# A gated graph network: a step's two quads taken apart on PE and VectorE, and ScalarE widening counts three units ahead instead of six

**Trace summary.** The page is one execution under the profiler, slowest core; times in us unless marked ns, Lnnn a source line. Parts: engine busy times, 40 slices in busy tenths (PEclk is TensorE's granted clock), DMA queues, the critical chain, the costliest instruction groups (busy, mean ns, idle before and its releaser), DMA issues.

```text
span 4349.0 us, 76481 instructions
## 1 busy us (share of the span) xinstructions
PE 3251.7 (75%) x24940; PEld 2776.8 (64%) x24941; DVE 2735.5 (63%) x7740; ACT 2592.2 (60%) x3881; POOL 3185.3 (73%) x3230
## 2 busy tenths in 40 slices
PE   6277777777777678786778788877767877887875
PEld 4155555555555567775777777777757767777774
DVE  7456555565656566665666666666656766666663
ACT  5156655565656566665666666666645656665662
POOL 4777777777777777736777777777667777777776
PEclk8588888888888889888989889898878998989997
DMA  8388888888888977787777877787966777777774
GB/s 270 108 236 230 229 230 234 228 234 225 236 225 235 286 262 248 259 251 232 245 249 254 267 237 257 253 267 231 301 204 228 257 240 256 240 247 244 254 241 131
DMA packets 782768, 1039.47 MB, mean 239 GB/s; under 512 B 91560, under 2 KB 656936, under 8 KB 782376
## 3 DMA queue, kind: packets, MB, share of 16 engines
q1 hardware_dynamic: 515064, 645.79, 45.2%
q0 software_dynamic: 152064, 311.63, 25.4%
q10 hardware_dynamic: 115248, 77.10, 5.6%
HBM read 783.68 MB, written 250.48 MB: 238 GB/s over the span
## 4 chain that ended last, share of the span: by engine, by line
POOL 68%; issue 21%; PE 4%; DMA 4%; DVE 1%; ACT 1%; POOLq 0%; DVEq 0%; ACTq 0%; SPq 0%
POOL ring_region L549 68%; DMA ring_region<-messages,edge_src 4%; PE psum L841 1%; PE psum L808 1%; PE psum L739 1%; PE psum L732 0%; PE psum L749 0%; PE psum L796 0%; DVE aggT L944 0%; ACT wide_counts L666 0%; PE psum L823 0%; DMA states<-temps 0%; DMA messages_region<-in_x 0%; PE psum L766 0%; PE psum L768 0%
## 5 line engine op out<-in xcount | busy, mean ns | idle before, releaser
L549 POOL DMA_INDIRECT ring_region<-messages,edge_src x3168 | 3131.2, 988 | 1072.4 <-issue 955.2
L666 ACT CAST wide_counts<-messages_region 128x864 fp32r<-128x864 f16 (+1 forms) x1596 | 1540.5, 1031 | 430.8 <-PE psum L841 410.7
L841 PE MATMUL psum<-wide_counts,message_halves 128*128 128x432 f32 x7448 | 1655.5, 382 | 0.5 <-DVE message_halves L1257 0.5
L841 PEld LDWEIGHTS psum<-wide_counts,message_halves 128*128 128x128 f32 x7448 | 1484.7, 201 | 88.1 <-ACT wide_counts L666 1.3
L808 PE MATMUL psum<-onehot,ring_region 128*128 128x36 bf16 x9504 | 316.6, 183 | 874.7 <-DMA ring_region<-messages,edge_src 867.2
L808 PEld LDWEIGHTS psum<-onehot,ring_region 128*128 128x128 bf16 x9504 | 284.3, 100 | 973.3 <-issue 964.6
L689 ACT CAST messages_region<-psum 128x504 f16<-128x504 f32 x1344 | 682.5, 611 | 199.8 <-PE psum L823 176.6
L1257 DVE TENSOR_TENSOR message_halves<-messages_region,message_halves 128x256 fp32r<-128x256 f32 (+1 forms) x1596 | 751.5, 471 | 55.0
L823 PE MATMUL psum<-messages_region 128*128 128x238 bf16 (+2 forms) x5376 | 718.8, 291 | 57.8 <-ACT messages_region L689 43.9
L1255 DVE CAST message_halves<-messages_region 128x256 fp32r<-128x256 f32 (+1 forms) x1596 | 616.1, 386 | 158.1 <-PE psum L841 155.7
L823 PEld LDWEIGHTS psum<-messages_region 128*128 128x128 bf16 x5376 | 516.5, 108 | 243.3 <-issue 50.5
(11 more groups left out here) (103 smaller groups left out, 1655.9 us busy)
## 6 DMA issues: line engine op xcount, KB each, us to landing
messages_region<-counts SPq DMA_DIRECT2D x532, 768.0 KB
counts<-messages_region SPq DMA_DIRECT2D x1344, 128.0 KB
ring_region<-messages,edge_src POOLq DMA_INDIRECT x3168
messages<-pieces_out ACTq DMA_DIRECT2D x98, 192.0 KB
messages_region<-plain SPq DMA_DIRECT2D x21, 896.0 KB, 9.2
temps<-states ACTq DMA_DIRECT2D x98, 128.0 KB
states<-temps ACTq DMA_DIRECT2D x98, 128.0 KB
plain<-temps ACTq DMA_DIRECT2D x98, 128.0 KB
```

What stands on the lines that cost most here:

```text
L549: nc.gpsimd.indirect_dma_start(out=rows[:, n % RING, h * QC + c, :], out_offset=None, in_=messages[layer], in_offset=bass.IndirectOffsetOn ...
L666: nc.scalar.copy(wide_counts[:, v % UBUF, :, cols], stage[v % ABUF][:, :, cols]).then_inc(s_wide, 1)
L841: mm = nc.tensor.matmul(psum[:, 6 + kg % 2, 0:DQ * W], halves[:, v % UBUF, b % HB, half * P:(half + 1) * P], wide_counts[:, v % UBUF, :, c ...
```

**Timings so far.**

| | before |
|---|---|
| median of three runs | 4355.9 us (4350.48 to 4358.45) |
| profiled execution: time, span | 4350.66 us, 4349.0 us |
| busy: PE, VectorE, ScalarE, GpSimd | 75%, 63%, 60%, 73% of the span |
| granted TensorE clock, mean | 0.869 of full speed |
| chain that ended last: GpSimd, issue | 68%, 21% |
| PE idle before the gathered sums (L808), released by the gathers' DMA | 867.2 us |

**Reference program.**

```python
h = jnp.maximum(layernorm(x), 0.0) @ lin_w.T + lin_b
for i in range(3):
    m = h @ weight[i]
    agg = jax.ops.segment_sum(m[src], dst, num_segments=12500)
    gi = agg @ w_ih.T + b_ih;  gh = h @ w_hh.T + b_hh      # split in r, z, n
    r = sigmoid(ir + hr);  z = sigmoid(iz + hz);  n = tanh(inn + r * hn)
    h = (1.0 - z) * n + z * h
return x + h
```

**Modification.** Each of a step's two quads gets its own semaphore for its gathers, its own count of sums, and one PSUM bank instead of a half of one of two alternating banks. PE sums quad 0, does messages and gates, then half of the step's counting rounds and dense blocks, then quad 1, then the other half. VectorE adds quad 0 at the start of its step and quad 1 between the two halves of its splits. GpSimd's ring slot is free when both quads of the step four before are summed. ScalarE's `widen(w)` is placed after unit w-3 and waits for it, not for w-6; the buffers stay as they are.

```diff
+PACE = 3
-    def units_and_sums(blocks_at, ahead):
+    def units_and_sums(blocks_at, ahead, back=UBUF * UN):
...
-            where = done[w - UBUF * UN] if w >= UBUF * UN else (0, TURN - 1)
+            where = done[w - back] if w >= back else (0, TURN - 1)
...
-        def window(n, q):
-            return psum[:, 4 + n % 2, q * W:(q + 1) * W]
+        def window(q):
+            return psum[:, 4 + q, 0:W]
...
                     if n >= RING:
-                        pool.wait_ge(s_sum, n + 1 - RING)
+                        pool.wait_ge(s_sum, 2 * (n + 1 - RING))
...
-                            ).then_inc(s_rows[n % RING], 16)
+                            ).then_inc(s_rows[n % RING][h], 16)
...
-                unit_used(act, w - UBUF * UN)
+                unit_used(act, w - PACE)
...
-                    layer_steps(layer, TILES_AT[layer], units_and_sums(AHEAD, True)[0])
+                    layer_steps(layer, TILES_AT[layer], units_and_sums(AHEAD, True, PACE)[0])
...
-            def rows_ready(n):
+            def rows_ready(n, h):
                 pe.wait_ge(s_oh, n + 1)
-                if n >= 2:
-                    pe.wait_ge(s_add, 2 * (n - 1))
-                pe.wait_ge(s_rows[n % RING], 16 * 2 * QC * (n // RING + 1))
+                if n:
+                    pe.wait_ge(s_add, 2 * n - 1 + h)
+                pe.wait_ge(s_rows[n % RING][h], 16 * QC * (n // RING + 1))
...
+            def quad_sums(n, h):
+                rows_ready(n, h)
+                for i in range(h * QC, (h + 1) * QC):
+                    sum_chunk(n, i)
...
-                        rows_ready(n)
-                        for i in range(2 * QC):
-                            sum_chunk(n, i)
+                        quad_sums(n, 0)
                     if s - 2 in tiles_at:
                         next_messages(layer, tiles_at[s - 2])
                     if s in tiles_at:
                         gate_products(layer, tiles_at[s], s, summed, wide is not None)
-                    if s < STEPS[layer] and layer == 0:
-                        for r in range(rounds_by(s), rounds_by(s + 1)):
-                            count_round(r)
-                    for d in blocks_at.get((layer, s), ()):
+                    rounds = range(rounds_by(s), rounds_by(s + 1)) if s < STEPS[layer] and layer == 0 else range(0)
+                    blocks_now = blocks_at.get((layer, s), range(0))
+                    for r in rounds[:len(rounds) // 2]:
+                        count_round(r)
+                    for d in blocks_now[:len(blocks_now) // 2]:
+                        dense_block(d)
+                    if s < STEPS[layer]:
+                        quad_sums(n, 1)
+                    for r in rounds[len(rounds) // 2:]:
+                        count_round(r)
+                    for d in blocks_now[len(blocks_now) // 2:]:
                         dense_block(d)
...
-                        add_step(layer, s, n, summed)
+                        load_lows(layer, s)
+                        add_quad(layer, s, n, 0, summed)
...
-                    for w in units.get((layer, s), ()):
+                    mine = units.get((layer, s), [])
+                    for w in mine[:len(mine) // 2]:
+                        split(w)
+                    if s < STEPS[layer]:
+                        add_quad(layer, s, n, 1, summed)
+                    for w in mine[len(mine) // 2:]:
                         while ended and UN * SLICES * (ended[0] + 1) <= w - UBUF * UN:
                             add_superblock(layer, ended.pop(0), s)
                         split(w)
```

More of the change, by code:

```diff
@@ L361, in gated_graph_layers @@
         s_brz = sem("bias_rz_ready")
-        s_rows = [sem(f"rows_gathered_{r}") for r in range(RING)]
+        s_rows = [[sem(f"rows_gathered_{r}_quad_{h}") for h in range(2)] for r in range(RING)]
         s_started = sem("steps_started")
         s_oh = sem("onehot_ready")
-        s_sum = sem("step_summed")
+        s_sum = sem("quad_summed")
         s_add = sem("gathered_sums_added")
@@ L711, in _ @@
                 for layer in range(LAYERS):
-                    layer_steps(layer, TILES_LAST[layer], units_and_sums(BEHIND, False)[0])
+                    layer_steps(layer, TILES_LAST[layer], units_and_sums(BEHIND, False, PACE)[0])
             act.end_ifs()
@@ L807, in sum_chunk @@
                 for k in range(PIECES):
-                    mm = nc.tensor.matmul(window(n, h), rows[:, n % RING, i, k * P:(k + 1) * P],
+                    mm = nc.tensor.matmul(window(h), rows[:, n % RING, i, k * P:(k + 1) * P],
                                           onehot[:, n % 3, i, :], start=(c == 0 and k == 0),
                                           stop=(c == QC - 1 and k == PIECES - 1))
-                if i == 2 * QC - 1:
+                if c == QC - 1:
                     mm.then_inc(s_sum, 1)
+            def quad_sums(n, h):
+                rows_ready(n, h)
+                for i in range(h * QC, (h + 1) * QC):
+                    sum_chunk(n, i)
             def count_round(r):
@@ L1116, in make_onehot @@
                 if n >= 3:
-                    dve.wait_ge(s_sum, n - 2)
+                    dve.wait_ge(s_sum, 2 * (n - 2))
                 first = quads_of(layer, s)[0]
@@ L1124, in _, with load_lows @@
             lows = {}
-            def add_step(layer, s, n, summed):
+            def load_lows(layer, s):
                 first = quads_of(layer, s)[0]
@@ L1134, in add_step, with add_quad @@
                         lows[first + k] = value
-                dve.wait_ge(s_sum, n + 1)
-                if s == 0 and layer:
+            def add_quad(layer, s, n, h, summed):
+                dve.wait_ge(s_sum, 2 * n + h + 1)
+                if s == 0 and layer and h == 0:
                     dve.wait_ge(s_zero, NT * layer)
@@ L1139, in add_step @@
                     dve.wait_ge(s_dadd, dense_done(summed, layer, s))
[L1140 to L1144, removed]
+                cols = aggT[:, bass.ds(lows[quads_of(layer, s)[h]], W)]
+                if n or h:
+                    dve.wait_ge(s_add, 2 * n + h)
+                nc.vector.tensor_tensor(cols, cols, window(h), ALU.add).then_inc(s_add, 1)
             def add_superblock(layer, kg, s):
```

**Forecast.** GpSimd's gathers were taken to bound the kernel nearly everywhere. A gain of 8.8 us at the layer ends and program end, against 2 us for ScalarE's copies, made 7 us less: 4349 us, range 4325 to 4370.

**Effect.** The edit hardly moved the run time (+0.36%).

With the change the kernel takes 4372.34 us (median of 11 runs, 4363.33 to 4380.42) against 4353.85 us before (12 runs, 4349.4 to 4363.44): a ratio of 1.0036, with a 95% interval of 1.0026 to 1.0046, so 18.5 us slower. The profiled execution took 4372.9 us, its span is 4370.8 us.

What follows compares the result with a forecast made beforehand.

Steps and rivals of the forecast that it cites:

- gathers bound the kernel: Nearly everywhere, GpSimd's 3168 gathers at 988 ns and their issue time fill 4086 us of the span.
- PE's waits inside the layers: PE's idle time before the gathered sums, 867.2 us or 2.2 us a step, only changes its place; steps get no shorter.
- The gain at the ends: At the two layer ends and the program's end, less dense work and fewer sums on the chain save 8.8 us.
- half of the dense work: At the two layer ends, dense work moved ahead of quad 1 takes about 3.9 and 3.7 us off the chain.
- half of the sums: At both layer ends and the program's end, half of the last gathered sums, 0.4 us, leaves the chain three times.
- the price of the pace: Behind the last gather, with three units ready instead of six, PE may wait for a copy or two: 2 us lost.
- 10 ns more a gather: If VectorE and ScalarE work fell more against the 3168 gathers, this would cost 32 us, giving 4381 us.

**Why the prediction was wrong.**

It forecast 7 us less; the kernel took 18.5 us more. The main cause is ScalarE's pace of three units, by way of the two layer ends, where GpSimd stands still until the last message of the layer is stored. With the quads apart as in the change but copies six units ahead the kernel took 4353.58 us, the time of before within the interval (0.9992, 0.9981 to 1.0002); with the copies at three units ahead as the only change it took 4382.11 us, 1.0050 of before.

**That gathers bound the kernel was right.** GpSimd issues gather after gather, each about 990 ns and 0.30 us of issue, and with the change waits 10.4 us in all for a ring slot, 9.8 before. PE's waits inside the layers therefore cost nothing that could be measured, and this held further than it was argued: with six units ahead at the layer ends alone, PE still waited 83.5 us for copies, and the kernel took 4351.78 us.

**The gain at the ends was right in kind, and too small.** The prediction put it at 8.8 us: 3.9 and 3.7 us for half of the dense work, and 0.4 us three times for half of the sums. With the quads apart at six units the first stand of GpSimd went from 74.9 and 77.6 us (two profiles) to 70.5, the second from 32.5 and 33.4 to 28.6, and the end of the program from 21.7 and 22.5 to 16.2: 16 us less. Half of the dense work ahead of the last quad is only 2.0 and 2.5 us of it, by a run with this work put back behind the last quad. A piece of 5.9 us is at the end, where nothing dense is left and 0.4 us were forecast. In the old order VectorE blended the tile before only when both last quads were added, so PE stood until then:

```profile
4319.77 0.67 PE L777 MATMUL psum<-ident,temps 128*128 128x128 f32 x2
...
4331.76 0.88 PE L808 MATMUL psum<-onehot,ring_region 128*128 128x36 bf16 x24 [6.53 <-DMA ring_region<-messages,edge_src]
4334.60 0.69 PE L777 MATMUL psum<-ident,temps 128*128 128x128 f32 x2 [1.96 <-DVE temps L1201]
```

These are PE's instructions in the timeline of the kernel before (start us, us; in brackets the idle time ahead). The tile's transposition (L777) came 2.84 us after the start of the last sums; with the change it came 0.52 us after (4357.83 and 4358.35 us in the chain), since VectorE's blend now needs quad 0 alone. These are 2.3 us of the end's gain; what the rest is wasn't traced.

**The step that failed is the price of the pace.** The prediction put it at 2 us, a copy or two of 1.03 us. Between six and three units ahead, with the quads apart, the first layer end went from 70.5 to 86.5 us and the second from 28.6 to 36.0: 23.4 us in those profiles, and 4353.58 to 4372.34 us in the medians. The mistake was to price the copies for which PE waits, and not what stands ahead of them in ScalarE's order. ScalarE's instructions in the last steps behind layer 0's gathers, in the change (timeline; ACTq is a DMA issue):

```profile
1975.85 1.27 ACT L667 CAST wide_counts<-messages_region 128x1296 fp32r<-128x1296 f16 x1
1975.86 0.38 ACTq L656 DMA_DIRECT2D messages<-pieces_out  x1
1976.34 0.44 ACTq L637 DMA_DIRECT2D states<-temps  x1
...
1977.75 0.35 ACT L640 COPY temps<-psum 128x256 f32<-128x256 f32 x1
1983.26 0.37 ACT L642 CAST pieces_out<-psum 128x256 bf16<-128x256 f32 x1 [5.16 <-DMA messages<-pieces_out]
...
1984.69 0.40 ACT L650 CAST pieces_out<-temps 128x256 bf16<-128x256 f32 x1 [1.05 <-DVE temps L1178]
1985.00 3.77 ACT L667 CAST wide_counts<-messages_region 128x864 fp32r<-128x864 f16 x4
```

And PE in the same stretch:

```profile
1976.02 3.02 PE L847 MATMUL psum<-wide_counts,message_halves 128*128 128x432 f32 x14
1985.96 4.79 PE L847 MATMUL psum<-wide_counts,message_halves 128*128 128x432 f32 x14 [6.92 <-ACT wide_counts L667]
1990.58 0.60 PE L780 MATMUL psum<-wmsg,temps 128*128 128x128 f32 x4
```

Two stores, of one tile's messages (L656) and of the next one's state (L637), are issued behind the step's copies. The next tile's first piece (L642) waits for the one to land; VectorE's addition of the next state (L1213) waits for the other, 7.44 us on the chain, and the second piece (L650) waits for VectorE. The next copies stand behind that piece. PE has 14 products, 3.02 us, ready to bridge this, and stands for 6.92 us. The last copies of a step in turn wait for PE to use a unit, and the next store is behind them, so a late step makes the next one late. With six units ready PE ran 28 products without a stop there:

```profile
1952.19 5.88 PE L847 MATMUL psum<-wide_counts,message_halves 128*128 128x432 f32 x28
1957.91 0.61 PE L780 MATMUL psum<-wmsg,temps 128*128 128x128 f32 x4
1958.40 5.90 PE L847 MATMUL psum<-wide_counts,message_halves 128*128 128x432 f32 x28
1964.16 0.68 PE L780 MATMUL psum<-wmsg,temps 128*128 128x128 f32 x4
```

That is the change with six units ahead, in the same steps: the layer's last message product starts 59.5 us behind the end of the last gather, with three units 79.1 us. At this place all of the pace's cost is on the critical path, since GpSimd can't gather until the last message is stored. Around the second layer end PE waits 8.8 us for copies with three units, and not at all with six.

**The gathers grew as well, and the sum left them unchanged.** The prediction had named 10 ns more a gather as the way to a slower kernel. They took 4096.0 and 4096.4 us in two profiles of before, and 4107.5 with the change, 3.6 ns a gather; also 4108.5 with the quads apart at six units and 4107.1 with the pace alone. For the quads apart the medians bear this out: at six units the layer ends and the end of the program are 16 us shorter, but the kernel took 4353.58 us against 4356.37 for before, run beside it, so about 13 us went into something else. For the pace alone they don't decide it: its ends are 19 us longer and its median 25.7 us, with an interval of 15 to 29.

What made them grow stays open. VectorE's work beside them can do it: in the trace of the change the 489 gathers with no VectorE instruction beside them took 947 ns in the mean, the others 1000 ns; and with VectorE's subtraction cut short (stale low halves), a gather of layers 1 and 2 fell from 988 and 992 to 960 and 959 ns, and the kernel to 4301.86 us. But that the change moved this work against the gathers isn't shown. VectorE's instructions are as many and as long as before, 7740 with 2737.7 us against 2735.5, and of the 11.3 us in the change's profile 9.6 are in layer 0, 6.7 of them up to the 1000th gather, ahead of the first subtraction, and these stayed when the subtraction was cut short. Part may be chance, since in that same stretch two kernels whose instructions there are the same, the quads apart at three and at six units, differ by 5.7 us.

Taken together, in these profiles: 24 us for the pace (first, second and last end), 16 us back from the quads apart, and 11 us for longer gathers make 19 us, where 18.5 were measured.

**What to carry to other kernels.**

In this kernel buffers filled ahead had to be priced by the longest stretch in which their filler, an in-order engine, is held by something else, and not by the filler's rate: three units, 3 us of PE, met stores that took 6.7 and 7.4 us to land. Look for that stretch where nothing hides it; the same wait showed no cost in the middle of a layer and cost 23 us at two layer ends. And a saving behind the bound engine is to be checked against the bound engine's own time: with the quads apart at six units the ends were 16 us shorter, and the kernel's time was that of before.

**What the runs showed of the hardware.**

An indirect gather on GpSimd took at least 941 ns and 0.30 us of issue here, and longer when VectorE worked beside it (947 and 1000 ns in the mean in the change). Cutting a subtraction with both inputs in SBUF from 426 to 176 ns (medians) took 28 and 33 ns from the mean gather of two layers, 55 us together by the spans of their gathers (2319.8 to 2264.9 us).

The Trainium skill, in "SBUF — State Buffer" under "Who interferes with whom", says that VectorE and GpSimd share a pair of SBUF ports. It says there too that a VectorE instruction with two SBUF inputs contends with a GpSimd instruction that reads SBUF. The run with the short subtraction agrees with this (988 and 992 to 960 and 959 ns), though no run shows the port itself. The same section of the Trainium skill reports that `tensor_tensor` did not stall DMAs, and infers the reason, that descriptor generation needs the shared write side, which `tensor_tensor` leaves free. For the gathers of this kernel, which read their indices from SBUF, a shorter `tensor_tensor` did make a difference, the 28 and 33 ns above.
